# Layer norm by groups, the expert choice on logits in two halves, and sums over tiles by matmuls, in an attention and mixture-of-experts kernel

## The diff under test

- Mean, variance, root and scale are computed by group (`measure`, `root`, `scale` take a group); the groups 2 and 3 come after the key remainder and the copy of the transposed input.
- The row maxima of the first four blocks of batch 0 are taken between the projections of the last group.
- The queries of batch 2 are loaded before the stores of the last group.
- The four best experts are chosen on the logits, in two halves: the first within the projections, the second in batch 0. The exponentials of the best four are summed by themselves, and the coefficients are not masked by the choice. GpSimd does the shift and the weighing.
- One-hot choices are bf16. Counts before a tile are accumulated in PSUM by sixteen matmuls of growing offset in place of VectorE's scan.
- Row lists, slot work and the loads of experts 8 to 15 come sooner. The natural weights lie in the softmax's buffer, and the tables hold 6 tiles in place of 7.

```diff
-    HOTS = 7
+    HOTS = 6
-        v_xn, v_xnT, v_qhl, v_kv = carve(early, [2 * GT * D, 2 * KC * GW, QBUF * 2 * KC * GW, 2 * 2 * GW])
+        v_qhl, v_xnT, v_xn, v_kv = carve(early, [QBUF * 2 * KC * GW, 2 * KC * GW, 2 * GT * D, 2 * 2 * GW])
-        v_wn, v_wo = carve(late, [KC * D + D, KC * D], at=WORK // 2)
+        v_wn, v_wo = carve(pt[:].rearrange("p a u q -> p (a u q)"), [KC * D + D, KC * D])
-        LIST_AT = 3 * NB + 2
+        LIST_AT = 2 * NB + 9
-        LN_PARTS = [(0, 1), (1, 2), (2, 4)]
-        COUNT_AT = (1, 6)
+        CHOICE_PARTS = [(0, 2), (2, 4)]
+        COUNT_AT = (0, 10)
...
 # sync queue
-                if g < 2:
-                    sp.wait_ge(q_stored[0], 64)
+                if g < 3:
+                    if g == 0 or g == 2:
+                        sp.wait_ge(q_stored[g // 2], 64)
                     for half in range(2):
                         load_q(g, half)
...
-            for g in range(1, NG):
+            for g in range(2, NG):
                 sp.wait_ge(q_stored[g], 64)
-            sp.wait_ge(w_ps, 3)
-            for half in range(2):
-                load_q(2, half)
             load_m(0)
...
 # GpSimd
             copy_k(0)
+            pool.wait_ge(k_ready, 2)
+            from_rows(2)
+            pool.wait_ge(qs_padded, 6)
             copy_k(1)
...
+            shift_logits(0)
+            add_bias(1)
+            weigh_choices(0)
+            for g in range(2, NG):
                 add_bias(g)
...
 # TensorE
                 for m in range(KC):
+                    if g == NG - 1:
+                        scores_for_max(0, 2 * m)
+                        scores_for_max(0, 2 * m + 1)
...
-                pe.matmul(bank[:, 2, 0:NT * E], below[:, :], flat, start=True, stop=True)
-                pe.matmul(bank[:, 2, NT * E:2 * NT * E], ones_b[:, :], flat, start=True, stop=True).then_inc(place_ps, 1)
+                wide = (NT + 1) * E
+                pe.matmul(bank[:, 2, 0:wide], below[:, :], flat, start=True, stop=False, skip_group_check=True)
+                for d in range(1, NT + 1):
+                    mm = pe.matmul(bank[:, 2, d * E:wide], ones_b[:, :], flat[:, 0:wide - d * E], start=False,
+                                   stop=(d == NT), skip_group_check=True)
+                mm.then_inc(place_ps, 1)
...
 # ScalarE
                 if g < NG - 1:
                     keep_xT(g + 1)
+                if g + 2 < NG:
+                    root(g + 2)
...
-                if g == 0:
-                    root(2)
                 if g + 2 < NG:
                     normalise(g + 2)
+                if g == 2:
+                    exp_tops(0)
+                    exp_logits(0)
...
 # VectorE
             measure(1)
+            keep_xT(0)
             scale(1)
-            keep_xT(0)
...
             measure(2)
-            scale(2)
...
             for g in range(NG):
                 dve.wait_ge(kh_ready, g + 1)
...
                 if g + 1 < NG:
                     keep_xT(g + 1)
+                if g + 2 < NG:
+                    scale(g + 2)
+                if g == 2:
+                    top_logits(0)
+                    top_experts(0, NT // 2)
+                    shift_tops(0)
+                if g == NG - 1:
+                    row_max(0, 1)
                 for m in range(KC):
...
+                    if g == NG - 1 and m == 0:
+                        row_max(0, 2)
+                        row_max(0, 3)
+                if g == 0:
+                    measure(3)
+                if g == 2:
+                    mark_choices(0)
+                    join_choices(0)
+                    row_max(0, 0)
...
-            def sum_over_tiles():
-                src, step = 0, 1
-                while step < NT:
-                    rt(dve.tensor_tensor(scan_t[:, 1 - src, PADT:, :], scan_t[:, src, PADT:, :],
-                                         scan_t[:, src, PADT - step:PADT + NT - step, :], ALU.add))
-                    src, step = 1 - src, 2 * step
...
-                if (b, s) == (0, 1):
-                    probabilities()
-                if (b, s) == (0, 3):
-                    top_probabilities()
...
+                if (b, s) == (0, 0):
+                    top_logits(1)
                 if (b, s) == (0, 1):
+                    top_experts(NT // 2, NT * 3 // 4)
...
-                if (b, s) == (2, 9):
-                    slot_numbers()
+                    slot_numbers()
                 if (b, s) == (2, 3):
+                    slot_tiles()
```

More of the change, by code:

```diff
@@ L225, in attention_and_experts @@
         dve_rt = sem("dve_rt")
+        tops_found = sem("tops_found")
+        tops_shifted = sem("tops_shifted")
+        tops_exped = sem("tops_exped")
+        sum_ready = sem("sum_ready")
         shifted = sem("shifted")
@@ L485, in _, with part_of, shift_logits, weigh_choices @@
             copy_k(0)
+            pool.wait_ge(k_ready, 2)
+            from_rows(2)
+            pool.wait_ge(qs_padded, 6)
             copy_k(1)
             pool.wait_ge(k_ready, 4)
-            for g in range(1, NG):
+            def part_of(part):
+                start, stop = CHOICE_PARTS[part]
+                ts = slice(start * GT, stop * GT)
+                return ts, (lambda ap: ap.to_broadcast([P, (stop - start) * GT, E]))
+            def shift_logits(part):
+                ts, wide = part_of(part)
+                pool.wait_ge(tops_found, part + 1)
+                pool.tensor_tensor(logits[:, ts], logits[:, ts], wide(top_w[:, ts, 0:1]), ALU.subtract
+                                   ).then_inc(shifted, 1)
+            def weigh_choices(part):
+                ts, wide = part_of(part)
+                pool.wait_ge(exped, part + 1)
+                pool.wait_ge(sum_ready, part + 1)
+                pool.tensor_tensor(logits[:, ts], probs[:, ts], wide(rowstat[:, ts].unsqueeze(2)), ALU.mult
+                                   ).then_inc(coef_ready, 1)
+            shift_logits(0)
+            add_bias(1)
+            weigh_choices(0)
+            for g in range(2, NG):
                 add_bias(g)
+            pool.wait_ge(coef_ready, 1)
             pool.wait_ge(xb_ready, NT)
-            pool.wait_ge(w_ps, 3)
-            from_rows(2)
-            pool.wait_ge(qs_padded, 6)
             copy_k(2)
+            pool.wait_ge(k_ready, 6)
+            shift_logits(1)
+            weigh_choices(1)
+            pool.wait_ge(coef_ready, 2)
             copy_k(3)
@@ L499, in _ @@
             pool.wait_ge(route_ready, 1)
-            COPIES = {3: 5, 9: 6, 14: 7}
+            pool.tensor_copy(slot_pf[:], slot_p[:]).then_inc(slots_cast, 1)
+            pool.wait_ge(slots_cast, 1)
+            COPIES = {5: 5, 11: 6}
             for t in range(NT):
@@ L510, in _ @@
                                        ).then_inc(hot_p_ready, 1)
+            pool.wait_ge(hot_p_ready, TOP_K * NT)
+            copy_k(7)
+            pool.wait_ge(k_ready, 2 * B)
             pool.wait_ge(coef_stored, 16)
@@ L583, in transpose_x, with queries, scores_for_max @@
                             t.then_inc(xT_ps, 1)
+            def queries(b, n, rows):
+                half, u, kv = block_of(n)
+                return ks[0:rows, b % KBUF, kv, :], qs[b % 3][0:rows, half, :, u * QC:(u + 1) * QC]
+            def scores_for_max(b, n):
+                N = b * NB + n
+                if N == 0:
+                    pe.wait_ge(masks, 20 + 4 * KBUF)
+                if n == 0:
+                    pe.wait_ge(k_ready, 2 * b + 2)
+                if n % NU == 0 and n < 2 * NU:
+                    pe.wait_ge(q_in[b % 3][n // NU], 64 * (b // 3 + 1))
+                    pe.wait_ge(qs_padded, 2 * (b % 3) + n // NU + 1)
+                if N >= 2:
+                    pe.wait_ge(max_done, N - 1)
+                k, q = queries(b, n, 96)
+                pe.matmul(bank[:, N % 2, :], k, q, start=True, stop=True).then_inc(p1_ps, 1)
             def project(g):
@@ L623, in _ @@
             last.then_inc(w_ps, 1)
[L625 to L639, removed]
             def transpose_max(b):
@@ L747, in count_choices @@
                 flat = chosen[:].rearrange("p t e -> p (t e)")
-                pe.matmul(bank[:, 2, 0:NT * E], below[:, :], flat, start=True, stop=True)
-                pe.matmul(bank[:, 2, NT * E:2 * NT * E], ones_b[:, :], flat, start=True, stop=True).then_inc(place_ps, 1)
-            pe.wait_ge(masks, 20 + 4 * KBUF)
-            for n in range(NB):
+                wide = (NT + 1) * E
[4 more added lines that the diff above has]
+                mm.then_inc(place_ps, 1)
+            for n in range(NB // 3, NB):
                 scores_for_max(0, n)
@@ L847, in _, with root @@
         def _(act):
[L848 to L851, removed]
+            def root(g):
+                ts = slice(g * GT, (g + 1) * GT)
+                act.wait_ge(var_ready, g + 1)
                 act.activation(std0[:, ts], var_e[:, ts], ACT.Sqrt).then_inc(std_ready, 1)
             def normalise(g):
```

(138 more changed lines are left out.)

125 lines of the change are left out of this document (48 added, 77 removed).

## The computation

```python
xn = _layernorm(x)                                  # (8, 256, 256)
# attention: 16 query heads of 16, one shared key and value head, causal
qkv = xn @ Wqkv_w.T + Wqkv_b
attn = softmax(where(causal, q @ k.T * 0.25, min))
a = (attn @ v).reshape(B, S, D) @ out_w.T + out_b
# experts: 16, the best 4 of each row
probs = softmax(xt @ w_router.T)                    # xt: xn as (2048, 256)
top_w, top_e = top_k(probs, 4)
top_w = top_w / sum(abs(top_w), -1, keepdims=True)
for e in range(16):
    coeff = sum(where(top_e == e, top_w, 0), -1)
    h = silu(xt @ w_gate[e]) * (xt @ w_up[e])       # 256 wide
    m = m + coeff[:, None] * (h @ w_down[e])
return x + a + m
```

## The kernel as it stood

| what | us |
|---|---|
| median of 3 runs | 498.12 (493.22 to 501.68) |
| the profiled execution, its own time | 496.01 |
| its span in the profile | 494.3 |
| first stage, up to the first score block with maxima subtracted | 0 to 72.25 |
| the eight batches | 72.25 to 213 |
| the expert tiles and the final merge | 213 to 494.3 |
| TensorE matmul busy over the span | 415.5 (84%) |
| VectorE busy over the span | 211.2 (43%) |
| ScalarE busy over the span | 185.8 (38%) |
| GpSimd busy over the span | 294.7 (60%) |

### Profiler output for the unedited kernel

One profiled execution on the slowest core, in us unless ns is written; L12 is line 12 of the kernel. 1 busy time (PEld: TensorE's weight loads), 2 busy tenths in 40 slices (PEclk: granted clock), 3 DMA queues, 4 the chain that ended last, 5 costly groups with the idle time before them and its releaser, 6 DMA issues.

```text
span 494.3 us, 6745 instructions
## 1 busy us (share of the span) xinstructions
PE 415.5 (84%) x1672; PEld 226.5 (46%) x1673; DVE 211.2 (43%) x515; ACT 185.8 (38%) x435; POOL 294.7 (60%) x298
## 2 busy tenths in 40 slices
PE   2779849776988888799899999999999999999920
PEld 1333324333444444345565565555555555555510
DVE  4554848979678675222222222222222222222210
ACT  4446204534457565532333233332333333333300
POOL 7928310110999502015888888888888888888740
PEclk9979657989699999999999999999999999999975
DMA  7269964958659828643545444445444444445226
GB/s 239 74 165 233 261 89 129 171 107 162 91 153 251 135 65 234 207 161 66 86 76 81 80 79 78 78 77 80 82 79 78 75 82 80 83 76 80 33 30 140
DMA packets 54034, 57.17 MB, mean 116 GB/s; under 512 B 11376, under 2 KB 48928, under 8 KB 53760
## 3 DMA queue, kind: packets, MB, share of 16 engines
q0 software_dynamic: 15440, 21.51, 26.1%
q1 hardware_dynamic: 25904, 22.87, 21.5%
q10 hardware_dynamic: 12672, 12.58, 8.8%
HBM read 37.40 MB, written 23.33 MB: 123 GB/s over the span
## 4 chain that ended last, share of the span: by engine, by line
PE 47%; issue 15%; POOL 12%; DVE 9%; DMA 8%; ACT 4%; SPq 2%; ACTq 0%; POOLq 0%; DVEq 0%
PE bank L785 14%; PE bank L801 7%; POOL late L520 7%; PE bank L665 4%; PE bank L639 3%; DVE pmax L1209 3%; PE bank L601 3%; PE bank L654 3%; PE bank L693 3%; DMA late<-xn_d,get_row 2%; POOL odd_d L534 2%; POOL out_dram L534 2%; PE bank L592 2%; PE bank L775 2%; PE bank L793 2%
## 5 line engine op out<-in xcount | busy, mean ns | idle before, releaser
L785 PE MATMUL bank<-wgu,late 128*128 x316 | 151.8, 603 | 3.0 <-issue 1.4
L520 POOL DMA_INDIRECT late<-xn_d,get_row x79 | 83.1, 1052 | 66.3 <-PE bank L654 23.7
L1331 DVE SCALAR_TENSOR_TENSOR late<-late,bank 128x256 f32<-128x256 f32 x79 | 37.9, 480 | 153.9 <-ACT late L995 146.7
L801 PE MATMUL bank<-wdn,late 128*128 x316 | 81.6, 381 | 1.5 <-DVE late L1338 1.5
L925 ACT ACTIVATE pt<-bank 128x512 f32<-128x512 f32 x96 | 56.0, 598 | 69.3 <-PE bank L654 68.4
L995 ACT ACTIVATE late<-bank 128x256 f32<-128x256 f32 x79 | 30.3, 383 | 130.3 <-PE bank L785 128.7
L1209 DVE TRANSPOSE_TENSOR_REDUCE pmax<-bank 128x16 f32<-128x512 f32 x96 | 66.2, 705 | 25.8 <-PE bank L639 24.6
L785 PEld LDWEIGHTS bank<-wgu,late 128*128 128x128 f32 x316 | 53.7, 190 | 46.4 <-issue 45.8
L534 POOL DMA_INDIRECT out_dram<-late,slots x40 | 63.5, 1588 | 19.1 <-issue 9.8
L534 POOL DMA_INDIRECT odd_d<-late,slots x39 | 61.9, 1587 | 12.8 <-issue 10.4
L801 PEld LDWEIGHTS bank<-wdn,late 128*128 128x128 f32 x316 | 53.9, 190 | 6.5 <-issue 2.4
(11 more groups left out here) (150 smaller groups left out, 402.4 us busy)
## 6 DMA issues: line engine op xcount, KB each, us to landing
qs_late<-q_d SPq DMA_DIRECT2D x40, 128.0 KB, 5.3
q_d<-early SPq DMA_DIRECT2D x16, 256.0 KB, 4.5
wgu<-in_L_ffn_w_gate_dram ACTq DMA_DIRECT2D x8, 512.0 KB
wgu<-in_L_ffn_w_up_dram ACTq DMA_DIRECT2D x8, 512.0 KB
wdn<-in_L_ffn_w_down_dram ACTq DMA_DIRECT2D x8, 512.0 KB
qs_wgu<-q_d SPq DMA_DIRECT2D x24, 128.0 KB, 4.7
xs<-in_L_attn_x_dram SPq DMA_DIRECT2D x4, 512.0 KB, 4.7
xn_d<-early SPq DMA_DIRECT2D x4, 512.0 KB, 4.7
```

The lines of the kernel that those rows point to most:

```text
L520: pool.indirect_dma_start(xg[:, j % RING, :], None, xn_d, bass.IndirectOffsetOnAxis(ap=get_row[:, j:j + 1], axis=0), bounds_check=last_row ...
L785: mm = pe.matmul(bank[:, 2 + buf, :], xT[:, buf, c, :], wgu[:, bass.ds(e * KC + c, 1), :], start=(c == 0), stop=(c == KC - 1))
L801: mm = pe.matmul(bank[:, 4 + buf, 0:D], hT[:, buf, c, :], wdn[:, bass.ds(e * FC + c, 1), :], start=(c == 0), stop=(c == FC - 1))
L1331: dve.scalar_tensor_tensor(out=hh[:, buf, :], in0=hh[:, buf, :], scalar=xg[:, r, bass.ds(e + D, 1)], in1=bank[:, 2 + buf, F:2 * F], op0=AL ...
```

## Measured

The edit saved 3.0% of the run time.

The changed kernel took 480.73 us (median of 4 runs, 478.77 to 483.32) against 497.06 us before: a ratio of 0.970, 95% interval 0.961 to 0.979. The profiled execution took 479.42 us, with a span of 477.7 us.

What follows compares the result with a forecast made beforehand. TensorE's waits, then full DMA engines and a serial sync queue, were taken to bound the start; VectorE routing little in the batches. 7 us there, 2 in batches, 1 for clock: 498 - 10 = 488 us, range 480 to 496.

Steps and rivals of the forecast that it cites:

- less routing work on VectorE: Batches 0 to 2: lighter routing on VectorE, less the sixteen added small matmuls, gains 2 us in all.
- the clock: Batch 0: the granted clock, 0.81 against 1.00 later, may gain from the shorter gap; another 1 us.
- worth at most 1 us a batch: Batches 0 to 2: late batches, with less VectorE routing, are only 1 us shorter, which caps the gain per batch.
- The start: Up to the start of batch 0: TensorE's shorter waits and earlier query loads together gain 7 us.
- Roots and remainders by group: Before the attention batches: about 6 us of TensorE's 7.8 us wait for the transposed input goes.
- The earlier loads of batch 2's queries: Sync queue before the first maxima transfer: eight loads took 4.21 us; moved earlier they still cost queue time, 1 us won.
- The first four maxima among the projections: Between the last projections: shortens a path that is then no longer the last; adds nothing.
- the stage moves forward as a block: Stage behind the transposed-input waits: DMA engines full (share 1.05), transfers issued one after another, so it shifts rather than shrinks.
- The way to a slower kernel: Last projections: VectorE's first choices and ScalarE's wait stall some 8 us, DMA window lost; about 502 us.
- The expert stage: Expert tiles behind the first 213 us: they keep their work, and no change is expected.

## Afterwards

### Why the prediction held in sum and missed in its parts

The forecast was 488 us with a range of 480 to 496; 480.73 us lies 0.7 us above its lower edge. The gain was 16.3 us, and the forecast had 10.

**The main cause, which the forecast sized at under a third of its worth: the batches.** It gave them 2 us for less routing work on VectorE, and 1 us more for the clock. They gave 9.7 us (140.78 to 131.08), 9.4 of it in two stretches, each from the issue of one batch's row maxima to the next. In the kernel before, lumps of routing of 1.4 to 2.5 us stood on VectorE ahead of the row maxima of the next batches. TensorE stood idle for them, 1 to 2 us at a time, and behind some of these waits it ran at half its clock. With 14 VectorE additions put back at these places (7.4 us of work), the changed kernel went from 480.73 to 492.27 us. With the sums by matmuls and the slot work in halves alone, the kernel before went from 497.67 to 489.86 us, and its batches took 135.27 us. Of the 4.2 us that they still lacked to 131.08, 3.0 stood in the second of the two stretches, behind a wait of 1.49 us for the maxima, at a clock of 0.82. Which part of the change removes that wait was not taken apart.

**The step that failed** was the comparison by which less routing was "worth at most 1 us a batch". It set a stretch of 18 us with 16.14 us of VectorE work beside one of 17 us with 9.61, and took 18 against 17 for the lengths of two batches. Both were cut at round times, so their length said nothing. Measured from one issue of maxima to the next, the batches took 16.7, 21.5, 20.3 and 17.4 us: the two in the middle, of which the forecast had no row, were together some 8 us longer than the other two.

**The clock** was put at 1 us, for the gap before batch 0. It did not act there: the granted clock of batch 0's first 12 us was 0.66 before and 0.60 after. It acted 30 to 60 us later, where it stood at 0.90 and 0.77 before and at 1.00 after. Two bunches of seven matmuls, put into TensorE's idle times with VectorE's work unchanged, took the stretch of 20.3 us to 16.8 at a clock of 1.00, and the kernel from 496.31 to 493.05 us. So in that stretch the clock was worth some 3 to 4 us. The stretch ahead of it, which the change shortened by 5.4 us, kept its length with these matmuls; there VectorE's work, 4.5 us less in the changed kernel, is the part that counted, and what the clock cost there was not taken apart. Nor does a wait of this length decide by itself: a wait of 1.32 us in the changed kernel was followed by products at full speed (1.07 us), and one of 1.31 us at the same place, in an execution with the VectorE additions but ahead of the first of them, by slower ones (1.61 us). The Trainium skill, "TensorE: Matmul & The Clock Gate", section "HAM oscillation — how this bites in real kernels", tells of a kernel in which the wait for a DMA behind each group of matmuls throttles TensorE again, every time. This case's rows agree in part: the eight products with the values took 1.94 us behind a wait of 2.03 us and 1.06 us at full clock, but not every wait was followed by a fall.

**The start** was forecast at 7 us and measured at 7.3, and that the two agree is luck, as the parts were not those foreseen. Roots and remainders by group were given 6 us, for two waits of TensorE for VectorE's copy of the transposed input, both put down to the scale of groups two and three. That holds for the longer (4.69 us); the other (3.16 us) stood behind the scale of group one, which the change also moves behind the copy. Done alone on the kernel before, this part sent the first query stores out 5.65 us sooner, but the first score block came only 4.0 us sooner, 68.25 us and not 72.25, and the time went from 497.67 to 494.11. The earlier loads of batch 2's queries were given 1 us; with them put back behind the last query stores, the block started 1.8 us later. The first four maxima among the projections were given nothing; together with whatever else changed there, 1.5 us are left (7.3 - 4.0 - 1.8), and no run isolates them. That the stage moves forward as a block held in part. In the changed kernel the first query stores and the maxima's transfer both moved by some 4 us (28.65 to 24.66 and 65.74 to 61.80), but with roots by group alone they moved by 5.65 and 4.05 us. And the maxima no longer wait behind query loads: their transfer goes out when the last query stores have landed, 4.1 us after the maxima are ready.

**The way to a slower kernel** that the forecast named had ScalarE's wait for GpSimd's shift of the logits stall the last projections. That wait was 0.27 us. The expert stage was forecast unchanged, and took 281.3 us before and 281.6 after.

### What to carry to other kernels

Cut a trace into stages by an event that comes once per stage, not at round times: two windows of like length hide a batch that takes 21 us among others of 16. Where an engine feeds a pipeline and also does work on the side, ask how long the longest piece of that work stands ahead of the feed, not what share of the time it is busy; split it and place it behind the feed. Price a short idle time of TensorE with the slow matmuls that may follow it: here 2.03 us were followed by some 10 us near half clock (0.55). One profile doesn't tell which wait will be followed by a fall, so compare several executions.

### What the runs showed of the hardware

VectorE's steps on 128x4 elements, 0.16 to 0.19 us each in the second group, took up to 1.75 us beside a GpSimd cast, in the scale of the third group, which the normalised input waited for. The timeline of the changed kernel:

```profile
16.42 3.72 POOL L463 CAST qs_wgu<-from_q 32x2048 fp32r<-32x2048 f32 x2
...
18.42 0.18 DVE L1113 RECIPROCAL rstd<-std 128x4 f32<-128x4 f32 x1
18.64 1.52 DVE L1114 TENSOR_TENSOR rstd<-rstd,var_e 128x4 f32<-128x4 f32 x1
...
20.19 0.16 DVE L1115 TENSOR_TENSOR rstd<-rstd,std 128x4 f32<-128x4 f32 x1
20.21 3.74 POOL L463 CAST qs_late<-from_q 32x2048 fp32r<-32x2048 f32 x2
20.39 1.75 DVE L1116 TENSOR_SCALAR rstd<-rstd 128x4 f32<-128x4 f32 x1
...
22.18 0.18 DVE L1117 RECIPROCAL rstd<-rstd 128x4 f32<-128x4 f32 x1
22.39 1.58 DVE L1118 SCALAR_TENSOR_TENSOR shift<-mv,rstd 128x4 f32<-128x4 f32 x1
```

The long steps end with a cast: 18.64 + 1.52 = 20.16 against 16.42 + 3.72 = 20.14, and 22.39 + 1.58 = 23.97 against 20.21 + 3.74 = 23.95. Started between two casts the same kind of step takes 0.16 us, and the reciprocals take 0.18 us during one. Three steps lost 4.4 us in all (1.52 + 1.75 + 1.58 less three times 0.16). With roots by group alone on the kernel before, two such steps took 1.80 and 1.52 us beside the casts, yet the third group's query stores still went out 5.0 us sooner than before (49.57 to 44.53 us); so these steps are not shown to be why that run gave 4 us and not 6. The Trainium skill, "SBUF — State Buffer", section "SBUF: two separate sides", says that VectorE and GpSimd share one pair of ports as an exclusive lock: whichever starts first holds it for its whole instruction, and VectorE needs it for operations with two inputs from SBUF or in a 2-port mode. The rows agree for the operations with two inputs; in which mode the TENSOR_SCALAR of 1.75 us ran, they do not show. No run moved the casts away, so the cause is read here and not tested.

The transfer of batch 0's maxima, in two small DMAs, took 6.5 us from issue to the matmul that waits for it when eight query loads went out ahead of it in its queue, and 3.2 us when four loads of keys did. With the query loads put ahead of it again in the changed kernel, it took 6.55 us.
